# State space: ten of sixteen drives scaled on ScalarE and transposed; expert choice: router weights stationary, 512 tokens moving

## The chip, the cores and the metric

The kernel runs on one core of a Trainium2 chip. The metric is the device time in microseconds (us) of one launch, the median of several runs. Below, PE is TensorE, DVE is VectorE, ACT is ScalarE, POOL is GpSimd and SP is SyncE, which only issues transfers here. Each engine works through its own list of instructions in order; semaphores (`wait_ge` and `then_inc`) tie the lists together.

## What is computed

A network of two layers over 8 batches of 512 tokens with 512 features. Only the two stages of the first layer that the change touches are shown; attention, a gated feed-forward block and a second mixture of experts follow them and are not touched.

```python
def _ssm_forward(x, W_in, W_dt, b_dt, A_log, D):          # D_STATE = 16, DT_RANK = 64
    A = -jnp.exp(A_log)
    dbc = jnp.einsum('bld,od->blo', x, W_in)
    delta_lr, Bm, Cm = jnp.split(dbc, [DT_RANK, DT_RANK + D_STATE], axis=-1)
    delta = jax.nn.softplus(jnp.einsum('blr,dr->bld', delta_lr, W_dt) + b_dt)
    delta_A = jnp.exp(delta[..., None] * A)
    delta_B_x = delta[..., None] * Bm[:, :, None, :] * x[..., None]
    _, h = jax.lax.associative_scan(combine, (delta_A, delta_B_x), axis=1)
    y = jnp.einsum('bldn,bln->bld', h, Cm) + x * D
    return y

def _L0_ffn_ref(x, router_w, router_b, expert_w, expert_b):  # 16 experts
    logits = xf @ router_w + router_b
    S = jax.nn.softmax(logits, axis=-1)
    G, idx = jax.lax.top_k(S.T, k)
    tokens = xf[idx]
    out = jnp.einsum('ekh,hd->ekd', tokens, expert_w) + expert_b
    weighted = G[..., None] * out
    y = jnp.zeros((bs, h), dtype=x.dtype).at[idx.reshape(-1)].add(weighted.reshape(-1, h))

h = _layernorm(x, axis=-1) * (1 + ca) + sa
x = x + ga * _L0_attn_ref(h, ...)        # the state space
h = _layernorm(x, axis=-1) * (1 + cb) + sb
x = x + gb * _L0_ffn_ref(h, ...)         # the expert choice
```

## The kernel before

**State space** (`state_space`). For each batch there are 64 steps, `i = 4 * n + j`, over 16 states `n` and 4 blocks `j` of 128 features. A step is a chain over four engines:

- PE makes the drive, delta times x times B of state n, into one of three PSUM banks `drive_ps` (`drive`, L615). The stationary operands are four blocks of `uT` (delta times x, tokens on the partitions, named `delta_xT` in the profile). The moving operands are diagonal matrices `diag` that hold B of state n. A float32 product of 128 by 128 counts as two matmul instructions in the profile, so one drive is eight.
- ACT makes the decay, exp(delta times A), into a ring of eight (`decay_of`, L408). It may run six to eight steps ahead of the scan.
- DVE scans along the 512 tokens (`scan`, L492).
- POOL multiplies the states by C (`weigh`, L334). PE then adds them up in PSUM over the states by four transposes of 128 by 128, one instruction each (`sum_out`, L625, three steps behind the scan).

POOL also makes the diagonal matrices, one instruction for each state, 16 in a batch (`diag_of`, L325). Drive `i` waits for the scan of step `i - 3`, which frees its bank. Between the steps of batch b each engine does pieces of the preparation (`front`) of batch b + 1. PE turns the normalized tokens (L565), projects them (L572, L591 to L593) and turns `u` (L602). ACT empties each piece out of the one bank `misc_ps` (`turned_x` L376 and L378, `split_dbc` L383 and L385, `rectify` L390 and L391, `soften` L395 and L397, `turned_u` L402). Each piece is tied to a step number written out by hand. PE does not turn the next block of tokens before ACT has emptied the last one.

**Expert choice** (`expert_choice`). For each batch, PE turns the tokens of the next batch (L1058), then computes the 16 router logits of each of four blocks of 128 tokens, and then the expert product `z` of four blocks (`three_pass`, L744 to L746: low times high, high times low, high times high, over four blocks of features). For the logits the tokens are stationary and the 16 columns of the router weights move: 48 products, each with a weight load of 128 columns. ACT takes the turned tokens out of PSUM (`full_of`, L919), DVE rounds them (`high_of`, L961), and POOL takes the difference (`low_of`, L888). DVE adds the router's bias and finds the maximum; ACT's exponential (L928) waits for that and stands behind `full_of` of the next batch in ACT's list.

## Time and profile before

| | |
|---|---|
| median of 3 runs | 3436.61 us (3436.09 to 3439.49) |
| the profiled execution | 3433.26 us, of which its span is 3431.4 us |
| mean granted TensorE clock | 0.911 of full speed |
| state space | about 150 to 1045 us of the span |
| expert choice | about 1045 to 1310 us |
| PE / DVE / ACT / POOL busy | 2862.6 / 2124.3 / 1451.1 / 1607.2 us |

Busy time is what the profile counts as work on an engine, and an engine's idle time is put down to the semaphore that came last. Start times are us from the start of the span. The granted clock is 1.00 at TensorE's 2.4 GHz and 0.50 at its 1.2 GHz; a value between them is a mean over a stretch in which it changed.

### The profile page before, as it was taken

To read this page: it belongs to the slowest core of one execution; us is meant where nothing else is said; L and a number is where in the kernel's file an instruction comes from. 1 tells how busy PE (TensorE), PEld (TensorE's weight loads), DVE (VectorE), ACT (ScalarE), POOL (GpSimd) and SP (SyncE) were. 2 spreads that over 40 slices of the span, in tenths; PEclk is the share of its full clock that TensorE was granted. 3 is DMA by queue.
4 is the path that set the end of the run, shared out by engine and by line. 5 is a ranking of instruction groups with operands and counts; after the bars stand their busy time and mean duration, and the time that the engine had idled before them with its cause. 6 is when DMAs were issued, how large, how long until landed. Compare 5 with 4: busy or idle time off the path is not lost. (4 is left out here: it accounts for less than half of the span.)

```text
span 3431.4 us, 62027 instructions
## 1 busy us (share of the span) xinstructions
PE 2862.6 (83%) x20192; PEld 2414.2 (70%) x20193; DVE 2124.3 (62%) x3454; ACT 1451.1 (42%) x3895; POOL 1607.2 (47%) x1502
## 2 busy tenths in 40 slices
PE   5499989898995992599998999579999999189866
PEld 1388888888894882477777777468888888178655
DVE  2387888778785536588887887334444444334377
ACT  0455545554541100388888888521111111233311
POOL 0399999899994432355554555211111121300043
PEclk8699999999996775799999999789999999599999
DMA  3112221121122311111111110221222221644466
GB/s 150 61 51 75 76 76 43 65 78 52 51 67 98 95 47 61 62 56 46 57 39 57 45 57 35 70 80 52 72 75 71 71 71 44 233 144 164 149 203 205
DMA packets 139896, 283.34 MB, mean 83 GB/s; under 512 B 19472, under 2 KB 21008, under 8 KB 138448
## 3 DMA queue, kind: packets, MB, share of 16 engines
q1 hardware_dynamic: 129376, 246.17, 21.5%
q0 software_dynamic: 10240, 33.56, 3.1%
q8 instruction: 160, 2.62, 0.3%
q14 instruction: 120, 0.98, 0.1%
HBM read 189.04 MB, written 90.64 MB: 82 GB/s over the span
## 5 line engine op out<-in xcount | busy, mean ns | idle before, releaser
L492 DVE TENSOR_TENSOR_SCAN state<-decay,drive_ps 128x512 f32<-128x512 f32 x512 | 611.7, 1211 | 163.7 <-PE drive_ps L615 141.9
L334 POOL TENSOR_TENSOR state_out<-state,c_row 128x512 f32<-128x512 f32 x512 | 653.0, 1296 | 74.4 <-DVE state L492 55.6
L615 PE MATMUL drive_ps<-diag_b,delta_xT 128*128 128x128 f32 x4096 | 549.7, 279 | 10.9 <-issue 5.9
L408 ACT ACTIVATE decay<-delta,a_neg 128x512 f32<-128x512 f32 x512 | 347.7, 716 | 407.8 <-DVE state L492 407.3
L615 PEld LDWEIGHTS drive_ps<-diag_b,delta_xT 128*128 128x128 f32 x4096 | 505.7, 195 | 15.8 <-issue 8.2
L1356 ACT ACTIVATE a_prob<-a_prob,a_top 128x128 f32<-128x128 f32 x1024 | 398.1, 396 | 31.6 <-DVE a_top L1461 31.6
L1292 POOL TENSOR_TENSOR a_prob<-a_prob,a_inv 128x512 f32<-128x512 f32 x256 | 276.0, 1093 | 223.4 <-DVE a_inv L1473 223.4
L625 PE MATMUL y_ps<-ssm_ident,state_out 128*128 128x128 f32 x2048 | 308.9, 277 | 43.7 <-POOL state_out L334 43.4
L625 PEld LDWEIGHTS y_ps<-ssm_ident,state_out 128*128 128x128 f32 x2048 | 234.4, 142 | 87.4 <-POOL state_out L334 64.5
L2405 POOL DMA_INDIRECT m_x<-scratch_sorted_y,m_slots x64 | 71.1, 1111 | 329.3 <-DVE m_slots L2528 319.3
L1468 DVE TENSOR_TENSOR a_prob<-a_mask,a_score 128x512 f32<-128x512 f32 x256 | 168.2, 678 | 61.1 <-PE a_score L1605 56.3
L1356 ACT ACTIVATION_READ_ACCUMULATOR a_prob<-a_prob,a_top 128x1 f32 x1024 | 198.2, 194 | 0.0
L1932 ACT CAST f_a_hi<-f_turned 128x512 fp32r<-128x512 f32 x64 | 34.5, 589 | 376.9 <-PE f_turned L2145 376.9
L744 PE MATMUL a_work<-w_qkv_hi,a_g_lo 128*128 128x512 f32 x384 | 161.5, 421 | 13.6 <-PEq L1553 9.3
L1461 DVE TENSOR_REDUCE a_top<-a_prob 128x4 f32<-128x512 f32 x256 | 168.3, 678 | 0.0
L1566 PE MATMUL a_work<-a_ident,a_prob 128*128 128x128 f32 x1024 | 135.0, 277 | 34.8 <-DVEq L1457 26.3
L1855 POOL TENSOR_SCALAR f_small<-f_ssq 128x1 f32<-128x1 f32 x32 | 10.1, 314 | 319.7 <-ACT f_square L1911 319.7
L746 PE MATMUL a_work<-w_qkv_hi,a_g_hi 128*128 128x512 f32 x384 | 155.7, 406 | 0.0
L745 PE MATMUL a_work<-w_qkv_lo,a_g_hi 128*128 128x512 f32 x384 | 154.6, 403 | 0.0
L1566 PEld LDWEIGHTS a_work<-a_ident,a_prob 128*128 128x128 f32 x1024 | 112.4, 141 | 54.7 <-POOL a_prob L1292 37.8
L325 POOL TENSOR_TENSOR diag_b<-ssm_ident,bT 128x512 f32<-128x512 f32 x128 | 139.6, 1091 | 20.1 <-DVE bT L479 20.1
L1364 ACT COPY a_probT<-a_work 128x512 f32<-128x512 f32 x256 | 132.5, 602 | 8.4 <-PE a_work L1566 8.0
(329 smaller groups left out, 6722.5 us busy)
## 6 DMA issues: line engine op xcount, KB each, us to landing
c_row<-scratch_c_rows SPq DMA_DIRECT2D x128, 256.0 KB, 3.1
m_x<-scratch_sorted_h SPq DMA_DIRECT2D x72, 256.0 KB, 2.6
scratch_sorted_y<-m_y SPq DMA_DIRECT2D x72, 256.0 KB, 2.0
wmod_sb<-in_L_wmod SPq DMA_DIRECT2D x2, 6144.0 KB, 24.4
x_in<-in_x_rows SPq DMA_DIRECT2D x8, 1024.0 KB, 5.7
x_res<-in_x_rows SPq DMA_DIRECT2D x8, 1024.0 KB, 6.4
scratch_x<-x_res SPq DMA_DIRECT2D x8, 1024.0 KB, 5.4
b_x<-scratch_x SPq DMA_DIRECT2D x8, 1024.0 KB, 7.2
```

What stands on the lines that cost most here:

```text
L334: nc.gpsimd.tensor_tensor(out_n[:, i % RING], state[:, i % RING], c_row[:, n % 4], ALU.mult).then_inc(s["out_done"], 1)
L408: nc.scalar.activation(decay[:, i % RING], delta[:, par, j], ACT.Exp, scale=a_neg[:, j, n:n + 1]).then_inc(s["decay_done"], 1)
L492: nc.vector.tensor_tensor_scan(state[:, slot], decay[:, slot], drive_ps[bank_of(i)][:], 0.0, ALU.mult, ALU.add).then_inc(s["scan_done"], 1)
L615: last = nc.tensor.matmul(drive_ps[bank_of(i)][:, t * P:(t + 1) * P], uT[:, par, t, j * P:(j + 1) * P], diag[:, n % 4, t], start=True, sto ...
L625: last = nc.tensor.matmul(y_ps[t][:, j * P:(j + 1) * P], out_n[:, i % RING, t * P:(t + 1) * P], ident[:], start=(i == 0), stop=(i >= UN - ...
L744: nc.tensor.matmul(out, lhs[1], rhs[0], start=start, stop=False)
L746: return nc.tensor.matmul(out, lhs[0], rhs[0], start=False, stop=stop)
L1292: nc.gpsimd.tensor_tensor(prob[:, n], prob[:, n], inv[:, n].rearrange("p (a k) -> p a k", k=1).broadcast_to([P, 4, P]), ALU.mult).then_inc ...
L1356: last = nc.scalar.activation(prob[:, n, k], prob[:, n, k], ACT.Exp, scale=-1.0, bias=top[:, n, k:k + 1], accum_out=sums[:, n, k:k + 1])
L1461: nc.vector.tensor_reduce(top[:, n], prob[:, n], AX.X, ALU.min).then_inc(s["top_done"], 1)
L1468: nc.vector.tensor_tensor(prob[:, n], mask[:].rearrange("p (a k) -> p a k", a=1).broadcast_to([P, 4, P]), score_ps[n % 4][:], ALU.subtract ...
L1566: last = nc.tensor.transpose(out[:, j], src[:, j * P:(j + 1) * P], ident[:])
```

## The change

In the state space, the drives of the ten states with `n % 3 != 0` are made another way. ACT multiplies `uT` by B as a per-token scale, four instructions for each state, into a ring of two (`scale_u`, `u_times_b`); PE then only transposes the result into the drive bank, four instructions instead of eight. The six other states keep their diagonal matrices. ACT's pieces of the preparation are placed four steps earlier, except for `turned_u`. `u` and the temporary of the softplus share one buffer.

In the expert choice, the router's weights are stationary (16 columns) and 512 tokens move, so that 12 products give the logits with experts on the partitions. ACT adds the bias on the way out of PSUM (`rows_of`), and four small transposes behind the first block of `z` turn the logits back. ACT writes the rounded tokens itself, straight from PSUM, so ACT has eight instructions where it had four, and DVE's rounding goes.

```diff
-    u = m.sb("delta_x", [P, KT, SEQ])
+    u = soft
-    diag = m.sb("diag_b", [P, 4, TT, P])
+    diag = m.sb("diag_b", [P, 3, TT, P])
+    u_times_b = m.sb("u_times_b", [P, 2, TT, DM])
+    SCALED = [n for n in range(NSTATE) if n % 3]
+    DIAGONAL = [n for n in range(NSTATE) if n % 3 == 0]
+    def used(b, states, ring, n):
+        k = states.index(n) - ring
+        return b * UN + (states[k] + 1 - (NSTATE if k < 0 else 0)) * KT
...
         def diag_of(b, par, n):
+            if n not in DIAGONAL:
+                return
...
+        def scale_u(b, par, n, tt):
+            if n not in SCALED:
+                return
+            k = SCALED.index(n)
+            if k == 0 and tt == 0:
+                act.wait_ge(s["uT_done"], (b + 1) * TT)
+                act.wait_ge(s["bT_done"], b + 1)
+            if tt == 0:
+                at_least(act, s["drive_full"], used(b, SCALED, 2, n))
+            nc.scalar.mul(u_times_b[:, k % 2, tt], uT[:, par, tt], bT[:, par, tt, n:n + 1]).then_inc(s["scaled_done"], 1)
...
                 decay_of(b, par, i)
+                if i // KT + 1 < NSTATE:
+                    scale_u(b, par, i // KT + 1, i % KT)
                 if more:
-                    if i in (10, 12, 14, 16):
-                        turned_x(b + 1, 1 - par, (i - 10) // 2)
-                    if i == 21:
+                    if i in (6, 8, 10, 12):
+                        turned_x(b + 1, 1 - par, (i - 6) // 2)
+                    if i == 17:
                         split_dbc(b + 1)
-                    if i in (27, 29, 31, 33):
+                    if i in (23, 25, 27, 29):
...
+            if j == 0 and n in SCALED:
+                pe.wait_ge(s["scaled_done"], (b * len(SCALED) + SCALED.index(n) + 1) * TT)
...
+                if n in DIAGONAL:
+                    last = nc.tensor.matmul(out, uT[:, par, t, cols], diag[:, DIAGONAL.index(n) % 3, t], start=True, stop=True)
+                else:
+                    last = nc.tensor.transpose(out, u_times_b[:, SCALED.index(n) % 2, t, cols], ident[:])
...
+                nc.scalar.activation(h_hi[:, par, j], turn_ps[j % 2][:], ACT.Identity, scale=mod[:, 4, j:j + 1],
+                                     bias=mod[:, 3, j:j + 1]).then_inc(s["hi_done"], 1)
                 nc.scalar.activation(full[:, j], turn_ps[j % 2][:], ACT.Identity, scale=mod[:, 4, j:j + 1],
                                      bias=mod[:, 3, j:j + 1]).then_inc(s["full_done"], 1)
+        def rows_of(b):
+            act.wait_ge(s["rows_full"], b + 1)
+            at_least(act, s["logit_full"], b)
+            nc.scalar.activation(by_row[:], rows_ps[:], ACT.Identity, bias=rb[:]).then_inc(s["rows_done"], 1)
...
-            for t in range(TT):
-                tok = slice(t * P, (t + 1) * P)
-                for k in range(KT):
-                    last_mm = three_pass(nc, logit_ps[:, t], (h_hi[:, par, k, tok], h_lo[:, par, k, tok]),
-                                         (rw_hi[:, k], rw_lo[:, k]), k == 0, k == KT - 1)
-                last_mm.then_inc(s["logit_full"], 1)
+            for k in range(KT):
+                last_mm = three_pass(nc, rows_ps[:], (rw_hi[:, k], rw_lo[:, k]), (h_hi[:, par, k], h_lo[:, par, k]),
+                                     k == 0, k == KT - 1)
+            last_mm.then_inc(s["rows_full"], 1)
...
+                if t == 0:
+                    pe.wait_ge(s["rows_done"], b + 1)
+                    at_least(pe, s["sub_done"], b)
+                    hold(pe, s["pause_pe"])
+                    for q in range(TT):
+                        last_mm = nc.tensor.transpose(logit_ps[:, q], by_row[:, q * P:(q + 1) * P], ident[0:E0, 0:E0])
+                    last_mm.then_inc(s["logit_full"], 1)
```

**ACT at the start of batch 0 of the state space.** Before, eleven decays stand in a row ahead of the first turned tokens:

```order
L402 COPY delta_xT<-misc_ps 128x512 x4
L408 ACTIVATE decay<-delta,a_neg 128x512 x11
L376 ACTIVATE hT<-misc_ps,mod_now 128x512
L378 ACTIVATE gated_h<-misc_ps,mod_now 128x512
L408 ACTIVATE decay<-delta,a_neg 128x512 x2
```

In the changed kernel each decay has a scaling of `uT` (L424) behind it. These are the last rows ahead of the first turned tokens, and the rows behind them:

```order
L430 ACTIVATE decay<-delta,a_neg 128x512
L424 ACTIVATE u_times_b<-delta_xT,bT 128x512
L430 ACTIVATE decay<-delta,a_neg 128x512
L424 ACTIVATE u_times_b<-delta_xT,bT 128x512
L387 ACTIVATE hT<-misc_ps,mod_now 128x512
L389 ACTIVATE gated_h<-misc_ps,mod_now 128x512
L430 ACTIVATE decay<-delta,a_neg 128x512
L424 ACTIVATE u_times_b<-delta_xT,bT 128x512
```

The first turned tokens move from behind the eleventh decay to behind the seventh, with seven scalings ahead of them.

**PE over the first drives of batch 0.** Each drive counts four matmuls here. Before, all of them are products with the diagonal matrices:

```order
L615 MATMUL drive_ps<-diag_b,delta_xT 128x128 x16
L565 MATMUL misc_ps<-ssm_ident,x_norm 128x128 x4
L615 MATMUL drive_ps<-diag_b,delta_xT 128x128 x8
L565 MATMUL misc_ps<-ssm_ident,x_norm 128x128 x4
L615 MATMUL drive_ps<-diag_b,delta_xT 128x128 x8
```

In the changed kernel the four drives of state 0 stay products, and from the fifth on they are transposes of `u_times_b`:

```order
L643 MATMUL drive_ps<-diag_b,delta_xT 128x128 x16
L589 MATMUL misc_ps<-ssm_ident,x_norm 128x128 x4
L645 MATMUL drive_ps<-ssm_ident,u_times_b 128x128 x8
L589 MATMUL misc_ps<-ssm_ident,x_norm 128x128 x4
L645 MATMUL drive_ps<-ssm_ident,u_times_b 128x128 x8
```

No drive changed its place; only the way in which it is made changed.

**PE at the router of batch 0 of the expert choice.** Before, behind the turned tokens of batches 0 and 1 stand 48 products whose moving operand has 16 columns, of which these are the first:

```order
L1058 MATMUL b_turn<-b_ident,b_xn 128x128 x32
L744 MATMUL b_logit_ps<-b_rw_hi,b_h_lo 128x16
L745 MATMUL b_logit_ps<-b_rw_lo,b_h_hi 128x16
L746 MATMUL b_logit_ps<-b_rw_hi,b_h_hi 128x16
L744 MATMUL b_logit_ps<-b_rw_hi,b_h_lo 128x16
```

In the changed kernel 12 such rows of 512 columns stand there, then `z` of the first block, and behind it the logits turned back (L1115):

```order
L1088 MATMUL b_turn<-b_ident,b_xn 128x128 x32
L773 MATMUL b_rows_ps<-b_h_hi,b_rw_lo 16x512
L774 MATMUL b_rows_ps<-b_h_lo,b_rw_hi 16x512
L775 MATMUL b_rows_ps<-b_h_hi,b_rw_hi 16x512
...
L775 MATMUL b_z_ps<-b_ew_hi,b_h_hi 128x512
L1115 MATMUL b_logit_ps<-b_ident,b_logit_rows 128x16 x4
L773 MATMUL b_z_ps<-b_ew_hi,b_h_lo 128x512
```

The logits reach DVE's PSUM tile behind the first quarter of `z` instead of ahead of it.

## Rows read from the trace of the kernel before

**Rows 1.** State space: us, busy (x) of PE, PEld, DVE, ACT, POOL; clock, DMA
```profile
150.00:1045.00 895.00, 816.15 (x6660) 757.97 (x6659) 719.18 (x694) 463.34 (x720) 823.06 (x677) 0.98 0.19 62
```

**Rows 2.** Costliest groups of instructions: busy us, mean ns, idle before them by releaser
```profile
L492 DVE TENSOR_TENSOR_SCAN state<-decay,drive_ps 128x512 f32<-128x512 f32 x512 | 611.7, 1211 | 163.7 <-PE drive_ps L615 141.9
L334 POOL TENSOR_TENSOR state_out<-state,c_row 128x512 f32<-128x512 f32 x512 | 653.0, 1296 | 74.4 <-DVE state L492 55.6
L325 POOL TENSOR_TENSOR diag_b<-ssm_ident,bT 128x512 f32<-128x512 f32 x128 | 139.6, 1091 | 20.1 <-DVE bT L479 20.1
```

**Rows 3.** Waits in the state space: us in total, times, longest
```profile
PE misc_ps L565 <- ACT gated_h L378: 21.7, 14, 2.9
```

**Rows 4.** DVE in order of time, batch 2: start, us, line [idle before]
```profile
379.22 2.45 DVE L505 TENSOR_TENSOR x_res<-x_res,y_ps 128x512 f32<-128x512 f32 x4
...
435.81 3.43 DVE L492 TENSOR_TENSOR_SCAN state<-decay,drive_ps 128x512 f32<-128x512 f32 x3
...
491.26 2.46 DVE L505 TENSOR_TENSOR x_res<-x_res,y_ps 128x512 f32<-128x512 f32 x4
```

**Rows 5.** POOL in order of time, end of batch 2
```profile
484.11 4.96 POOL L334 TENSOR_TENSOR state_out<-state,c_row 128x512 f32<-128x512 f32 x4
```

**Rows 6.** ACT in order of time: the first decays, and one pair of steps of batch 2
```profile
148.55 6.26 ACT L408 ACTIVATE decay<-delta,a_neg 128x512 f32<-128x512 f32 x10
...
423.59 0.71 ACT L408 ACTIVATE decay<-delta,a_neg 128x512 f32<-128x512 f32 x1
...
427.29 0.71 ACT L408 ACTIVATE decay<-delta,a_neg 128x512 f32<-128x512 f32 x1
```

**Rows 7.** PE in order of time, the last steps of the state space
```profile
1035.80 0.60 PE L625 MATMUL y_ps<-ssm_ident,state_out 128*128 128x128 f32 x4
1036.24 1.06 PE L615 MATMUL drive_ps<-diag_b,delta_xT 128*128 128x128 f32 x8
1037.13 1.24 PE L625 MATMUL y_ps<-ssm_ident,state_out 128*128 128x128 f32 x8
...
1042.61 1.12 PE L625 MATMUL y_ps<-ssm_ident,state_out 128*128 128x128 f32 x4 [0.57 <-POOL state_out L334]
```

**Rows 8.** PE in order of time, around a pause in batch 7
```profile
948.40 2.84 PE L615 MATMUL drive_ps<-diag_b,delta_xT 128*128 128x128 f32 x24
953.14 4.54 PE L615 MATMUL drive_ps<-diag_b,delta_xT 128*128 128x128 f32 x24 [1.89 <-DVE state L492]
```

**Rows 9.** TensorE by stretch: start:end, us, PE busy (x), granted clock, DMA
```profile
952.00:956.00 4.00, 2.86 (x16) 0.73 0.34 80
1042.00:1043.00 1.00, 0.43 (x3) 0.81 0.00 0
1168.00:1169.00 1.00, 1.00 (x11) 0.95 1.02 319
1182.00:1183.00 1.00, 1.00 (x5) 0.72 0.00 0
```

**Rows 10.** DVE reading the logits: min/median/max ns, first and last start
```profile
L983 DVE TENSOR_TENSOR b_logit<-b_logit_ps,b_rb x8: 214/214/216, 1109.3 to 1294.2; 128x64 f32<-128x64 f32 x8
```

**Rows 11.** PE and ACT in order of time, one batch of the expert choice
```profile
1162.65 0.39 PE L745 MATMUL b_z_ps<-b_ew_lo,b_h_hi 128*128 128x512 f32 x1
1162.88 0.39 PE L746 MATMUL b_z_ps<-b_ew_hi,b_h_hi 128*128 128x512 f32 x1
1165.69 2.98 ACT L919 ACTIVATE b_full<-b_turn,b_mod 128x512 f32<-128x512 f32 x4
1167.61 0.26 PE L744 MATMUL b_logit_ps<-b_rw_hi,b_h_lo 128*128 128x16 f32 x1
...
1176.67 0.78 PE L744 MATMUL b_z_ps<-b_ew_hi,b_h_lo 128*128 128x512 f32 x1
1177.25 0.63 PE L745 MATMUL b_z_ps<-b_ew_lo,b_h_hi 128*128 128x512 f32 x1
1177.67 0.63 PE L746 MATMUL b_z_ps<-b_ew_hi,b_h_hi 128*128 128x512 f32 x1
```

More of the change, by code:

```diff
@@ L425, in step @@
                 decay_of(b, par, i)
+                if i // KT + 1 < NSTATE:
+                    scale_u(b, par, i // KT + 1, i % KT)
                 if more:
-                    if i in (10, 12, 14, 16):
-                        turned_x(b + 1, 1 - par, (i - 10) // 2)
-                    if i == 21:
+                    if i in (6, 8, 10, 12):
+                        turned_x(b + 1, 1 - par, (i - 6) // 2)
+                    if i == 17:
                         split_dbc(b + 1)
-                    if i in (27, 29, 31, 33):
-                        rectify(b + 1, 1 - par, (i - 27) // 2)
-                    if i in (28, 30, 32, 34):
-                        soften(b + 1, (i - 28) // 2)
+                    if i in (23, 25, 27, 29):
+                        rectify(b + 1, 1 - par, (i - 23) // 2)
+                    if i in (24, 26, 28, 30):
+                        soften(b + 1, (i - 24) // 2)
                     if i in (49, 52, 55, 58):
@@ L609, in drive @@
                 pe.wait_ge(s["uT_done"], (b + 1) * TT)
-            if j == 0:
-                pe.wait_ge(s["diag_done"], b * NSTATE + n + 1)
+            if j == 0 and n in DIAGONAL:
+                pe.wait_ge(s["diag_done"], b * len(DIAGONAL) + DIAGONAL.index(n) + 1)
+            if j == 0 and n in SCALED:
+                pe.wait_ge(s["scaled_done"], (b * len(SCALED) + SCALED.index(n) + 1) * TT)
             before = {0: -3, 1: 0, 2: -1, UN - 1: UN - 2}.get(i, i - 2)
@@ L614, in drive @@
             for t in range(TT):
-                last = nc.tensor.matmul(drive_ps[bank_of(i)][:, t * P:(t + 1) * P], uT[:, par, t, j * P:(j + 1) * P],
-                                        diag[:, n % 4, t], start=True, stop=True)
+                out, cols = drive_ps[bank_of(i)][:, t * P:(t + 1) * P], slice(j * P, (j + 1) * P)
+                if n in DIAGONAL:
+                    last = nc.tensor.matmul(out, uT[:, par, t, cols], diag[:, DIAGONAL.index(n) % 3, t], start=True, stop=True)
+                else:
+                    last = nc.tensor.transpose(out, u_times_b[:, SCALED.index(n) % 2, t, cols], ident[:])
             last.then_inc(s["drive_full"], 1)
@@ L829, in _ @@
         for dst, src in ((ident[:], d["ident"]), (same_e[:], d["same_e"]), (before[:], d["before"]),
-                         (rb[:], d["L0_rb"].partition_broadcast(P)), (eb[:], d["L0_eb"].partition_broadcast(P)),
+                         (rb[:], d["L0_rb"].rearrange("(e a) -> e a", a=1)), (eb[:], d["L0_eb"].partition_broadcast(P)),
                          (rw[:], d["L0_rw"].rearrange("(k p) n -> p k n", p=P))):
-            sp.dma_start(dst, src).then_inc(s["const_in"], 16)
+            with nc.allow_non_contiguous_dma("a few constants"):
+                sp.dma_start(dst, src).then_inc(s["const_in"], 16)
         for b in (0, 1):
@@ L955, in norm @@
                                         ALU.mult).then_inc(s["norm_done"], 1)
-        def high_of(b, par):
-            at_least(dve, s["z_full"], (b - 1) * TT)
-            for j in range(KT):
-                dve.wait_ge(s["full_done"], b * KT + j + 1)
-                nc.vector.tensor_copy(h_hi[:, par, j], full[:, j]).then_inc(s["hi_done"], 1)
         def step(b, par, last):
@@ L971, in step @@
                 front(b + 2, par)
-            if last is None or last < BATCH - 1:
-                high_of(b + 1, 1 - par)
             if last is None or last < BATCH - 2:
```

40 lines of the change are left out of this document (21 added, 19 removed).

## Prediction, made before the changed kernel was run

> **What bounds the kernel now.** I read four views in this order: the busy time by stretch, the costliest groups with the idle time before them, the chain of instructions in order of time for one batch, and the granted clock around two pauses. The chain that ended last shows only the last stage, so the two stages of this change have to be read by their own waits.
>
> State space. In its 895 us POOL is busy 823, PE 816, DVE 719 and ACT 463 [rows 1]. The reader should see two engines close to full, a third waiting for them, and one with 430 us to spare. DVE's scans were preceded by 163.7 us of idle time, 141.9 of it until PE had the drive, and POOL's products by 74.4, mostly until DVE had the scan [rows 2]. In the back half of a batch POOL runs without a gap, four products in 4.96 us, 1.24 each [rows 5]. So PE bounds some steps, through DVE, and POOL the others. A batch takes 491.26 - 379.22 = 112.0 us [rows 4].
>
> Expert choice. A batch takes (1294.2 - 1109.3)/7 = 26.4 us [rows 10]. PE is its bound: the 48 router products take from 1167.61 to 1176.67, 9.1 us, and `z` follows at once [rows 11]. Only the turning at its start has a hole, because ACT comes to it at 1165.69, 2.6 us after `z` of the batch before ended (1162.88 + 0.23) [rows 11].
>
> **State space, part by part.**
>
> PE. A transposed group of four starts at 1035.80, a drive at 1036.24 and the next group at 1037.13 [rows 7]: a drive by products costs 0.89 us of PE, four transposes cost 0.44. 8 batches x 40 drives x 0.45 = 144 us go; 816 becomes 672.
>
> POOL. Ten of 16 diagonal matrices go: 80 x 1.09 = 87 us [rows 2]; 823 becomes 736. That is now the highest load.
>
> ACT. 320 scalings come. The trace has no such instruction. The nearest row is the decay, the same size from and to SBUF with a scale for each partition: ten in 6.26 us, 0.63 each [rows 6]; the bounds are 0.5 and 0.72. I take 0.63: 320 x 0.63 = 202, and 463 becomes 665. On average this fits into ACT's slack, but not everywhere. One pair of steps with `rectify` and `soften` takes 427.29 - 423.59 = 3.70 us [rows 6]; two scalings make it 4.96. DVE wants two scans (3.43/3 = 1.14 each when nothing holds it [rows 4]) and an addition, about 3.0 us. Over the four such pairs of a batch ACT falls 4 x 1.96 = 7.8 us behind, out of a lead of at most six steps, 6.8 us, which the scalings before it have already worn down. I let 2 us of it reach DVE in each of the seven batches that prepare another: 14 us. The bounds are 0 and 8 a batch.
>
> The pieces placed four steps earlier. PE stood 21.7 us waiting for ACT to empty a turned block [rows 3]. ACT came to it only behind its tenth decay, which waits for a scan; now it comes behind the sixth. That wait is part of DVE's 141.9 and is not counted twice. The shared buffer of `u` and the softplus adds no wait: the temporary is written again only behind the next batch's projections, which PE issues after it has turned `u`. The ring of three diagonals serves six states, so it is looser than four for 16.
>
> DVE has nothing added or removed, but it becomes the engine to follow. Busy 719 holds scans at a mean of 1.21; back to back they take 1.14, so 719 - 512 x 0.07 = 683 is the least. With about half of them back to back it is 702. Its idle time without the waits on PE was 895 - 719 - 142 = 34; I keep it, since it holds the first batch's start and the pauses where the program loops. Waits on PE that stay: a step with a product costs PE 0.89 + 0.44 = 1.33 against DVE's 1.14, so 24 x 0.19 = 4.6 us a batch, 36 in all. The preparation pieces have to fit into the scaled steps, which leave 1.14 - 0.88 = 0.26 each. Sum: 702 + 34 + 36 + 14 = 786, a stage of 786 instead of 895: -109, rounded to -110. It lies 50 above POOL's load, so POOL does not decide on its own; POOL's own bound would be 736 and some waits.
>
> Two alternatives are weighed here, because the new drives keep PE on transposes alone for eight steps at a time. The trace has one such stretch. From 1037.13 to the end PE has only transposes, four each 1.22 us [rows 7], and the clock fell in the stretch 1042 to 1043, at 1042.6 by its mean of 0.81 [rows 9], 4.6 us after the last product had ended. In batch 7 the products ended at about 951.1 (24 of them from 948.40 at 0.11 each), PE stood still until 953.14 [rows 8], and the clock fell at 953.9 (0.73 over 952 to 956 [rows 9]), 2.8 us after the products, although new ones had begun by then. Sparse transposes held the clock longer than a short pause between products did, so I read them as work for the clock. In the changed kernel eight, not four, stand in each 1.2 us. The clock stays, in my forecast.
>
> The Trainium skill, "TensorE: Matmul & The Clock Gate", section "Part 4: PE-mode transpose", says that full clock "doesn't engage" for the transpose mode, as it does not count as a busy engine in the same way. By that rule this change would put PE at 1.2 GHz in its scaled steps; the first rival has the time. The trace speaks against the rule as far as its one stretch goes.
>
> **Expert choice.** The router becomes 12 products of 512 columns: 0.23 us each at full clock (1162.65 to 1162.88), 0.42 at half (1177.25 to 1177.67) [rows 11], so 2.7 us, or 5.1, for 9.1. The turning gets longer. ACT, 0.21 us sooner since DVE's bias addition is gone [rows 10], now needs two instructions of about 0.7 for each block [rows 11]. PE's fourth block waits for four of them, so the router starts about 2.4 + 2.8 + 0.4 = 5.6 us after `z` ended, against 4.5 now: +1.1. Four small transposes: +0.3. DVE's rounding and POOL's difference are not on PE's way: they are for the batch after.
>
> The clock. At present it falls at 1168.95, in the router's narrow products, although PE has no gap there, and is back at 1182.56, 5.9 us after the first `z` product of 1176.67 [rows 9, 11]. So about 14 products of `z` cost 0.42 instead of 0.23: 2.7 us. Now the wide products begin at the router. If the clock still falls in the hole ahead of it, it is back at most 5.9 us after the router's start, and 2.7 us are lost in router and `z` together; if it does not, none. So a batch changes by -9.06 + 2.7 + 1.1 + 0.3 - 2.7 = -7.7 at best and -5.0 if the clock always falls. I take -5.3, nearer the case in which it falls, since the hole stays: 8 x -5.3 = -42. The first batch starts up about 1 us later, as its `full_of` has eight instructions; the constants ACT now waits for land well before the first turned block.
>
> **The sum.** 3433.26 - 110 - 42 = 3281 for an execution like the profiled one. That execution was 3.35 us under the median of 3436.61, so the median of the changed kernel is 3285.
>
> **The rivals.**
>
> *Slower: the clock falls in the transposed drives.* A scaled step then costs PE 2 x 0.88 = 1.76 us. With 40 of them, 24 product steps at 1.33 and the rest of PE's batch (816/8 - 64 x 1.33 = 17), a batch is 70 + 32 + 17 = 119 against 112: +56 over eight, less the 42 of the expert choice: +14, 3450. It turns into a loss when a batch passes 112 + 42/8 = 117.3, so from about 38 of the 40 scaled steps at half clock. For it speaks that the clock did fall in the last transposes; against it, that these were half as dense and held it 4.6 us.
>
> *ACT sets the pace.* A scaling costs 0.72 or the lead is gone when `rectify` comes; then 8 us of each batch reach DVE instead of 2: +42, 3327. For it speaks the count of four pairs above; against it, that PE's projections slow the scans there too and give ACT time, and that ACT has states 6 and 9 without scalings around them.
>
> *POOL's load is all that is left.* ACT and PE hide, and the stage is 736 + 15 for its start: -144; the clock holds in the expert choice, 8 x -7 = -56. Together -200, 3237. For it speaks POOL without a gap in the back half [rows 5].
>
> **Chances and range.** Forecast (3255 to 3305) 0.50; ACT 0.22; POOL 0.17; clock 0.06; the rest, among it a scaling that PE waits for in each state, 0.05. From 3235 to 3335 no more than 2 in 10 is left out. About 0.2% (7 us) is what a measurement of this kernel can tell. Of the named cases only the clock's ends slower; some of it, partial, would end within 0.2%. Faster 0.92, same 0.02, slower 0.06.
>
> **What would show it.** State space: a batch near 98 us between two additions of `y` (112 now); POOL busy about 735, ACT about 665; DVE's waits on PE near 40 and some on ACT's decay in the steps with `rectify`; the 21.7 us on `gated_h` nearly gone; the clock still near 0.98. Expert choice: about 21 us a batch, no narrow products, the clock's mean above 0.71. The prediction is wrong if the clock in the state space is well below 0.95, if a scaling takes over 0.72 us, or if the idle time before the drives names `u_times_b`.

## The result, and the profile after

| | before | changed |
|---|---|---|
| median on the same chip, 4 runs each | 3438.05 us (3436.09 to 3445.89) | 3293.8 us (3290.42 to 3296.79) |
| ratio, with its 95% interval | | 0.9579 (0.9567 to 0.9592) |
| span of the profiled execution | 3431.4 us | 3292.1 us |
| mean granted TensorE clock | 0.911 | 0.915 |

The changed kernel takes 144 us less; 3285 had been forecast, 9 us below the median. That it came so near is in part luck: the two halves of the forecast were off by more than that, in opposite directions, the state space giving less and the expert choice more. The state space, from the first scan to the last store of `x_res`, went from 895 to 810 us. That is -85, where -110 stood in the sum. The expert choice, from that store to the last probabilities, went from 250.1 to 193.4 us: -57 for -42. From there to the end of the span it is 2137 us for 2135.

The row that answers to [rows 1]: us, busy (x) of PE, PEld, DVE, ACT, POOL, then clock and DMA.

```profile
150.00:960.00 810.00, 700.24 (x5383) 612.80 (x5382) 710.28 (x694) 644.65 (x1041) 745.30 (x599) 0.98 0.21 68
```

PE's load fell by 116 us and ACT's rose by 181. The clock stands at 0.98, as in [rows 1]. POOL is busy 745 of 810 us. DVE, with 710, idles for 100. The groups that answer to [rows 2], and the new ones (busy us, mean ns, idle before them by releaser):

```profile
L516 DVE TENSOR_TENSOR_SCAN state<-decay,drive_ps 128x512 f32<-128x512 f32 x512 | 599.6, 1205 | 88.3 <-PE drive_ps L643 63.7 <-POOL state_out L345 10.2 <-PE drive_ps L645 8.6
...
L521 DVE TENSOR_SCALAR skip_out<-gated_h,skip_d 128x512 f32<-128x512 f32 x32 | 40.2, 1257 | 0.0
...
L345 POOL TENSOR_TENSOR state_out<-state,c_row 128x512 f32<-128x512 f32 x512 | 656.3, 1314 | 68.2 <-DVE state L516 45.8
...
L424 ACT ACTIVATE u_times_b<-delta_xT,bT 128x512 f32<-128x512 f32 x320 | 228.0, 713 | 5.9 <-PE drive_ps L645 5.8
```

DVE waited for drives 72.3 us (63.7 + 8.6), where it had been 141.9. Nearly all of that is ahead of drives still made by products (L643), hardly any ahead of the transposed ones (L645). The wait of [rows 3] shrank but did not go (us in total, times, longest):

```profile
PE misc_ps L589 <- ACT gated_h L389: 14.5, 9, 3.3
```

One batch on DVE, answering to [rows 4], from one addition of `y` to the next:

```profile
362.50 2.46 DVE L529 TENSOR_TENSOR x_res<-x_res,y_ps 128x512 f32<-128x512 f32 x4
...
371.55 3.70 DVE L521 TENSOR_SCALAR skip_out<-gated_h,skip_d 128x512 f32<-128x512 f32 x1
...
398.01 2.55 DVE L516 TENSOR_TENSOR_SCAN state<-decay,drive_ps 128x512 f32<-128x512 f32 x2 [2.29 <-PE drive_ps L643]
402.35 1.22 DVE L516 TENSOR_TENSOR_SCAN state<-decay,drive_ps 128x512 f32<-128x512 f32 x1 [1.79 <-PE drive_ps L643]
...
464.45 2.46 DVE L529 TENSOR_TENSOR x_res<-x_res,y_ps 128x512 f32<-128x512 f32 x4
```

A batch takes 464.45 - 362.50 = 101.95 us; it was 112.0, and 98 had been forecast. Two waits of one place make 4.1 us of it. They belong to the four drives of state 6. ACT and PE show where they come from:

```profile
394.37 0.67 ACT L402 ACTIVATE delta<-misc_ps,b_dt 128x512 f32<-128x512 f32 x1
...
399.15 0.67 ACT L402 ACTIVATE delta<-misc_ps,b_dt 128x512 f32<-128x512 f32 x1
```

```profile
393.40 1.06 PE L643 MATMUL drive_ps<-diag_b,delta_xT 128*128 128x128 f32 x8
395.09 0.49 PE L615 MATMUL misc_ps<-dbc_hi,w_dt_hi 64*128 64x512 f32 x1 [0.64 <-ACT delta L402]
...
396.92 1.06 PE L643 MATMUL drive_ps<-diag_b,delta_xT 128*128 128x128 f32 x8
...
399.88 0.50 PE L615 MATMUL misc_ps<-dbc_hi,w_dt_hi 64*128 64x512 f32 x1 [0.57 <-ACT delta L402]
```

PE may project the next block of delta only when ACT has emptied the one bank. ACT now does so every 4.78 us (394.37 to 399.15), since two decays, two scalings, `rectify` and `soften` stand between. PE is in order, so the drive behind the projection is late: 3.5 us lie between two drives (393.40 to 396.92), for the 1.14 of a scan. Only 0.8 of them is standing: the first drive takes 0.89 and the projection starts at 395.09. The other 2.7 are PE's own work, a drive by products, a projection and two additions to `y` between two scans.

In the expert choice, the row answering to [rows 10] gives 19.7 us a batch ((1154.0 - 1016.2)/7) for 26.4:

```profile
L1018 DVE TENSOR_TENSOR b_logit<-b_logit_ps,b_top x8: 224/224/226, 1016.2 to 1154.0; 128x64 f32<-128x64 f32 x8
```

One batch of it on PE, then ACT and DVE, answering to [rows 11]:

```profile
1056.22 0.40 PE L775 MATMUL b_z_ps<-b_ew_hi,b_h_hi 128*128 128x512 f32 x1
1056.45 1.03 PE L1088 MATMUL b_turn<-b_ident,b_xn 128*128 128x128 f32 x8
1059.56 0.66 PE L1088 MATMUL b_turn<-b_ident,b_xn 128*128 128x128 f32 x4 [2.08 <-ACT b_full L955]
1060.90 1.11 PE L1088 MATMUL b_turn<-b_ident,b_xn 128*128 128x128 f32 x4 [0.68 <-ACT b_full L955]
1061.67 0.78 PE L773 MATMUL b_rows_ps<-b_h_hi,b_rw_lo 128*16 128x512 f32 x1
...
1065.50 0.39 PE L773 MATMUL b_z_ps<-b_ew_hi,b_h_lo 128*128 128x512 f32 x1
```

```profile
1058.06 0.78 ACT L953 ACTIVATE b_h_hi<-b_turn,b_mod 128x512 fp32r<-128x512 f32 x1
...
1057.51 0.23 DVE L1018 TENSOR_TENSOR b_logit<-b_logit_ps,b_top 128x64 f32<-128x64 f32 x1
```

The router starts 5.2 us after `z` ended (1056.45 to 1061.67) and takes 3.8 us with its 12 products, part of them at half clock. The clock, by stretch, answering to [rows 9]:

```profile
1059.00:1060.00 1.00, 0.44 (x4) 0.42 (x4) 1.00 (x2) 1.00 (x2) 0.00 (x0) 1.00 0.13 51
1060.00:1061.00 1.00, 0.32 (x4) 0.10 (x2) 1.00 (x3) 1.00 (x3) 0.00 (x0) 0.68 1.00 387
1061.00:1062.00 1.00, 1.00 (x5) 0.90 (x6) 0.72 (x5) 1.00 (x2) 0.08 (x1) 0.50 1.06 358
...
1063.00:1064.00 1.00, 1.00 (x4) 0.38 (x3) 0.33 (x1) 0.52 (x1) 1.00 (x2) 0.62 0.96 260
```

It fell in the hole ahead of the router and was back before the router ended: 3.4 us at half. In the kernel before it was 13.7 us (1168.90 to 1182.56; the prediction has 1168.95).

### The profile page after: what moved, and what is told of

Its sections match the earlier page's. It is cut to its first block and busy times, and to the rows that moved or that the text cites. A ratio compares the mean times of both kernels' runs of the same rounds, so it can differ in the third digit from the quotient of the medians.

```text
span 3292.1 us, 59218 instructions
## 1 busy us (share of the span) xinstructions
PE 2698.4 (82%) x18656; PEld 2202.7 (67%) x18657; DVE 2090.2 (63%) x3414; ACT 1657.0 (50%) x4255; POOL 1525.5 (46%) x1422
## 5 line engine op out<-in xcount | busy, mean ns | idle before, releaser
L345 POOL TENSOR_TENSOR state_out<-state,c_row 128x512 f32<-128x512 f32 x512 | 656.3, 1314 | 68.2 <-DVE state L516 45.8
L516 DVE TENSOR_TENSOR_SCAN state<-decay,drive_ps 128x512 f32<-128x512 f32 x512 | 599.6, 1205 | 88.3 <-PE drive_ps L643 63.7
L430 ACT ACTIVATE decay<-delta,a_neg 128x512 f32<-128x512 f32 x512 | 355.3, 715 | 79.6 <-DVE state L516 79.2
L654 PE MATMUL y_ps<-ssm_ident,state_out 128*128 128x128 f32 x2048 | 317.4, 282 | 50.5 <-POOL state_out L345 40.3
L424 ACT ACTIVATE u_times_b<-delta_xT,bT 128x512 f32<-128x512 f32 x320 | 228.0, 713 | 5.9 <-PE drive_ps L645 5.8
L645 PE MATMUL drive_ps<-ssm_ident,u_times_b 128*128 128x128 f32 x1280 | 201.6, 283 | 25.5 <-ACT u_times_b L424 13.3
L643 PE MATMUL drive_ps<-diag_b,delta_xT 128*128 128x128 f32 x1536 | 206.3, 278 | 6.3 <-issue 3.9
L643 PEld LDWEIGHTS drive_ps<-diag_b,delta_xT 128*128 128x128 f32 x1536 | 188.9, 194 | 9.5 <-issue 4.8
L645 PEld LDWEIGHTS drive_ps<-ssm_ident,u_times_b 128*128 128x128 f32 x1280 | 154.7, 146 | 35.3 <-DVE state L516 15.5
```

What stands on the lines that cost most here:

```text
L345: nc.gpsimd.tensor_tensor(out_n[:, i % RING], state[:, i % RING], c_row[:, n % 4], ALU.mult).then_inc(s["out_done"], 1)
L424: nc.scalar.mul(u_times_b[:, k % 2, tt], uT[:, par, tt], bT[:, par, tt, n:n + 1]).then_inc(s["scaled_done"], 1)
L430: nc.scalar.activation(decay[:, i % RING], delta[:, par, j], ACT.Exp, scale=a_neg[:, j, n:n + 1]).then_inc(s["decay_done"], 1)
L516: nc.vector.tensor_tensor_scan(state[:, slot], decay[:, slot], drive_ps[bank_of(i)][:], 0.0, ALU.mult, ALU.add).then_inc(s["scan_done"], 1)
L643: last = nc.tensor.matmul(out, uT[:, par, t, cols], diag[:, DIAGONAL.index(n) % 3, t], start=True, stop=True)
L645: last = nc.tensor.transpose(out, u_times_b[:, SCALED.index(n) % 2, t, cols], ident[:])
```

## The experiments

"The changed kernel" is the one above, at 0.9579 of the kernel before. Each ratio is against runs of the kernel before on the same chip. Intervals are 0.0012 to 0.0018 to either side, so two ratios can be told apart when they are some 0.0026 apart, 9 us; nearer than that the traces have to decide.

**Each half alone.** The old `expert_choice` with the new `state_space`, and the reverse.

> The changed state space with the expert choice of before. If the two parts are independent, as I read the two traces, this takes the state space's part alone: the stage went from 895.5 to 810.1 us between its first scan and its last store, so about -85 us against before. If the state space's shorter stage also helped the stage behind it (clock, transfers), it would be more than -90; if the whole gain of the expert choice hung on the new state space, -139.

> The changed expert choice with the state space of before. Independent parts: about -57 us against before, with 19.7 us a batch instead of 26.4, and the state space at 112 us a batch. If the two parts interact, the two gains do not add up to the 139 us between the two profiled spans.

Measured: the new state space alone 3346.34 us, 0.9746 (0.9730 to 0.9762), -87.7; the new expert choice alone 3382.04, 0.9850 (0.9833 to 0.9868), -52.0. Together that is -139.6, for the -144 of the whole change, so within the noise the halves add up, and each carries its own error: 22 short, and 10 too much.

**The pieces at their old places.**

```diff
-                    if i in (6, 8, 10, 12):
-                        turned_x(b + 1, 1 - par, (i - 6) // 2)
-                    if i == 17:
+                    if i in (10, 12, 14, 16):
+                        turned_x(b + 1, 1 - par, (i - 10) // 2)
+                    if i == 21:
...
```

`rectify` and `soften` go back by four steps as well.

> The changed kernel with ACT's pieces of the preparation at their old places (turned tokens behind decays 10, 12, 14 and 16, and so on). My prediction gave the earlier places the end of 21.7 us of waiting of PE for the turned blocks, which was within DVE's waits. If the earlier places matter, PE's waits on the emptied blocks go from 14.5 back to 25 us or more, ACT's pieces come later still behind the scalings, and the kernel is 15 to 40 us slower than the changed one. If they don't, it is within 7 us.

Measured: 3403.16 us, 0.9914 (0.9897 to 0.9930), 0.0335 or 115 us above the changed kernel. This is the largest effect of the study. This kernel is only 30 us faster than the one before, and the expert choice alone is worth 52. So ten scaled states with the pieces left where they were make the state space slower than before, by about 20 us. Its stage ends at 1064. Its waits in the stretch 150 to 960, the whole stage as in [rows 1], and a piece of it on PE:

```profile
DVE state L516 <- PE drive_ps L643: 107.7, 73, 5.4
...
DVE state L516 <- PE drive_ps L645: 62.9, 33, 5.4
...
PE misc_ps L589 <- ACT gated_h L389: 46.0, 21, 5.8
```

```profile
150.00:1064.00 914.00, 737.57 (x5384) 641.27 (x5384) 704.39 (x696) 655.80 (x1042) 745.74 (x599) 0.93 0.20 61
```

```profile
398.17 1.11 PE L589 MATMUL misc_ps<-ssm_ident,x_norm 128*128 128x128 f32 x4 [3.89 <-ACT gated_h L389]
399.08 1.91 PE L645 MATMUL drive_ps<-ssm_ident,u_times_b 128*128 128x128 f32 x8
```

ACT comes to the turned block behind its decays and their scalings. PE stands 3.89 us on it, the drives behind it are late, and so are the scans on which ACT's next decays wait. I read this as a loop over three engines, where the chain of [rows 3] had cost 21.7 us with ACT half idle. Over the whole stage DVE waits 175.0 us for drives (112.1 and 62.9), where it was 72.3. The clock is part of it: it averages 0.93 here for 0.98. In the piece shown it fell at 396.4, in PE's standstill, and was back at 406.7, so the eight transposes at 399.08 take 1.91 us, where such eight took 1.04 at full clock at 393.24. How much of the 115 us is the clock and how much the waits is not separated.

**More and fewer scaled states.** `n % 3` becomes `n % 2` (eight scaled), `n % 4` (twelve) and `n % 8` (fourteen; there `turned_u` is also three steps earlier).

> The changed kernel with 8 of 16 states scaled (the odd ones). PE gets 64 drives by products back, 64 x 0.45 = 29 us, POOL gets 16 matrices more, 17 us, ACT has 64 scalings fewer, 39 us. If PE's product steps set the pace of DVE, as I now hold, it is 8 to 25 us slower than the changed kernel. If ACT does, it is faster.

> The changed kernel with 12 of 16 states scaled (all but 0, 4, 8 and 12). PE and POOL have 29 and 17 us less, ACT 39 us more (685 of about 805). If the product steps alone set the pace it is 5 to 15 us faster than the changed kernel. With 14, ACT stood 116 us waiting for drives to free its ring of two, and the kernel was 50 us slower, so the ring, not ACT's load, may decide from the third scaled state in a row on: then it is 10 to 30 us slower.

> The changed kernel with 14 of 16 states scaled (only states 0 and 8 keep their diagonal matrices), and ACT's four copies of the turned u three steps earlier, which the longer chain of scaled states needs. PE then has no drive by products for 28 steps, about 40 us, at a time. Theory 1 (transposes count as work for the clock): the granted clock in the state space stays at 0.95 or more. Theory 2 (the rule of the skill that they do not): the clock falls to half within some us of each such stretch and the stage's mean is 0.7 or less, and the kernel is slower than before. For the time, theory 1 says that ACT is now too full (128 scalings more, 0.61 us each, 78 us, on a load of 645 of 810), so it is 0 to 40 us slower than the changed kernel, not faster.

Measured: eight 3305.63 us, 0.9620 (0.9604 to 0.9637); twelve 3312.46, 0.9644 (0.9628 to 0.9660); fourteen 3343.22, 0.9730 (0.9713 to 0.9746). Ten is best of the four, with 14, 22 and 52 us to the others. With fourteen, PE's load over its whole stage (150 to 1012) is 685.61 us, the lowest of the four, and yet the stage is the longest. The first pair of rows shows what DVE and ACT waited for in the stretch 150 to 960; the second answers the slower rival:

```profile
DVE state L516 <- PE drive_ps L645: 116.8, 72, 4.9
ACT u_times_b L424 <- PE drive_ps L645: 116.5, 59, 6.5
```

```profile
439.00:470.00 31.00, 22.37 (x178) 18.98 (x176) 29.17 (x34) 25.23 (x42) 30.83 (x26) 1.00 0.13 43
...
L654 PE MATMUL y_ps<-ssm_ident,state_out 128*128 128x128 f32 x86 | 13.4, 277 | 3.2 <-POOL state_out L345 2.8
L645 PE MATMUL drive_ps<-ssm_ident,u_times_b 128*128 128x128 f32 x84 | 12.8, 275 | 1.1 <-DVE state L516 1.1
L626 PE MATMUL misc_ps<-ssm_ident,softplus_tmp 128*128 128x128 f32 x16 | 2.6, 286 | 4.3 <-ACT delta_xT L413 4.2
```

From 438.1 to 470 us PE did nothing but transposes (the three groups are all it had), and the granted clock was 1.00 from 439 on. So transposed drives alone do not bring the clock down. The Trainium skill, "TensorE: Matmul & The Clock Gate", section "Part 4: PE-mode transpose", would have it at half there; here the trace disagrees.

The clock does not stay up in the whole stage with fourteen, though: its mean is 0.92, which neither theory had (0.95 or more, 0.7 or less). In batch 2 it fell in or close behind pauses of PE: at 381.2, after PE had waited 2.25 us for ACT's turned block, and at 418.8, in a wait of 3.06 us for `rectify`. With the pieces at their old places it even came back after nothing but transposes: between 389.2 and 408.7 PE had no other work, and the clock rose at 406.7.

What costs is, as I read the 116.5 us, the ring of two: with scaled states in a row, state n + 1 is scaled into the buffer that the drives of state n - 1 have to leave first, and ACT is behind with its decays when that happens. No run has a wider ring, and in the same stretch PE also waits 34.5 us for `rectify` and 29.3 for the turned `u`, so the ring's own share is not shown.

**Half the scaling.** ACT scales half of the columns in all but the first eight of the 320 instructions; the other half of the drives keeps old data, so the result is wrong.

```diff
+            width = DM if isinstance(b, int) and b == 0 and k < 2 else DM // 2
-            nc.scalar.mul(u_times_b[:, k % 2, tt], uT[:, par, tt], ...
+            nc.scalar.mul(u_times_b[:, k % 2, tt, 0:width], uT[:, par, tt, 0:width], ...
```

> The changed kernel with only the first 256 of the 512 features scaled by B, so half of the scaling is left out (the drives of the other features keep old values); PE's work is the same. It takes about 0.27 x 310 = 84 us from ACT and nothing from any other engine. If ACT's load is what keeps the stage 24 us above my sum (through PE's waits on u_times_b, on the emptied pieces and so on), the kernel gets 15 to 35 us faster than the changed one. If PE's product steps and DVE's own work set the pace, it gets less than 7 us faster.

Measured: 3285.33 us, 0.9569 (0.9552 to 0.9586), not distinguishable from the changed kernel. ACT's load fell by 62.6 us and DVE's waits on products only from 63.7 to 60.5; the stage's last store came 7.1 us sooner. ACT's load as such is not what is left. The two waits at state 6 show it best. PE now stands 0.21 us at the first projection, and DVE still waits 1.86 and 1.37 us, 3.2 of the 4.1 us of before:

```profile
391.89 0.49 PE L616 MATMUL misc_ps<-dbc_hi,w_dt_hi 64*128 64x512 f32 x1 [0.21 <-ACT delta L402]
...
394.81 2.55 DVE L517 TENSOR_TENSOR_SCAN state<-decay,drive_ps 128x512 f32<-128x512 f32 x2 [1.86 <-PE drive_ps L644]
398.73 1.22 DVE L517 TENSOR_TENSOR_SCAN state<-decay,drive_ps 128x512 f32<-128x512 f32 x1 [1.37 <-PE drive_ps L644]
```

Over the seven batches that prepare another, the waits at this place fall from 28.2 to 22.2 us, while PE's standing for `rectify` falls from 8.0 to 0.6. So about 6 of the 28 us come from ACT, and the rest is PE's own work in these steps.

```profile
150.00:960.00 810.00, 697.17 (x5382) 609.41 (x5381) 709.47 (x696) 582.01 (x1041) 745.30 (x601) 0.98 0.22 70
...
L517 DVE TENSOR_TENSOR_SCAN state<-decay,drive_ps 128x512 f32<-128x512 f32 x512 | 599.6, 1205 | 84.3 <-PE drive_ps L644 60.5 <-PE drive_ps L646 9.6 <-POOL state_out L345 9.3
```

**The skip products two steps later.** In the changed kernel one skip product of a batch took 3.70 us (371.55 above), inside a stretch in which POOL had no gap:

```profile
366.27 8.70 POOL L345 TENSOR_TENSOR state_out<-state,c_row 128x512 f32<-128x512 f32 x7
```

```diff
-                if i in (10, 11, 18, 19):
-                    skip_of(b, par, (10, 11, 18, 19).index(i))
+                if i in (12, 13, 18, 19):
+                    skip_of(b, par, (12, 13, 18, 19).index(i))
```

> The changed kernel with DVE's first two skip products behind scans 12 and 13 instead of 10 and 11. In the changed kernel the one behind scan 10 takes 3.7 us where it takes 0.46 alone, because it starts in the middle of seven POOL products without a gap; all 32 take 40.2 us where they took 25.1. If DVE's own work is what the batch runs on in its front half, and two steps later POOL has gaps (it waits for DVE there), the mean goes from 1257 to about 800 ns and the kernel gets 8 to 15 us faster. If the front half is bound by PE instead, the mean falls and the time stays within 4 us.

Measured: 3297.43 us, 0.9597 (0.9581 to 0.9613); no gain. DVE's load fell by the 8 us that were to be had, and its waits ahead of drives rose by 6.6 (69.9 + 9.0 for 72.3). A faster DVE arrives earlier at drives that are not there.

```profile
150.00:960.00 810.00, 702.56 (x5381) 614.24 (x5380) 702.39 (x693) 643.88 (x1041) 745.25 (x599) 0.97 0.22 68
...
L516 DVE TENSOR_TENSOR_SCAN state<-decay,drive_ps 128x512 f32<-128x512 f32 x512 | 599.9, 1205 | 96.2 <-PE drive_ps L643 69.9 <-POOL state_out L345 11.6 <-PE drive_ps L645 9.0
```

**Other states with products.** If PE's steps are too full where a product meets a projection, the product can be given to another state.

```diff
-    SCALED = [n for n in range(NSTATE) if n % 3]
-    DIAGONAL = [n for n in range(NSTATE) if n % 3 == 0]
+    SCALED = [n for n in range(NSTATE) if n not in (0, 3, 7, 9, 12, 15)]
+    DIAGONAL = [n for n in range(NSTATE) if n in (0, 3, 7, 9, 12, 15)]
```

> The six states with products are 0, 3, 7, 9, 12, 15 in place of 0, 3, 6, 9, 12, 15; nothing else changes, so every engine has the same work. In the changed kernel's trace two scans of each of the seven batches that prepare another wait 2.29 and 1.79 us for a drive of state 6, whose eight-column-block products (0.89 us) share PE's steps with two delta projections. Theory A (what is left of DVE's waits is PE pieces that fall into product steps, not ACT's pace and not the product's 0.19 us): these two waits mostly go, DVE's idle time before scans falls from 88 to about 65, and the kernel takes 15 to 28 us less than the changed one, ratio to the kernel before 0.950 to 0.954. Theory B (ACT's four pairs with rectify and soften set that place): ACT has the same work there, the waits move to state 7 or stay, and the ratio is 0.957 to 0.960.

> The states with products are 0, 4, 7, 9, 13, 15, so that also the four projections behind the turned block, and the last turned u, meet transposed drives. Theory A: the waits of 0.67, 0.25 and 0.47 us near these projections go as well: another 5 to 10 us less than with 7 alone, ratio 0.947 to 0.952. Theory B (ACT sets the pace): states 1, 2 and 3 are now scaled one behind another while ACT also turns x, 12 pairs of decay and scaling at 1.22 us and four turned blocks at 1.4 against DVE's 12 scans of 1.2, so ACT falls 5 us behind in each batch and some of it reaches DVE: ratio 0.957 or more, and DVE's idle time names decay or the transposed drives.

Measured: with 7 in place of 6, 3300.26 us, 0.9604 (0.9589 to 0.9619); with 4, 7 and 13, 3303.5, 0.9612 (0.9597 to 0.9627). Theory A's time did not come: the waits ahead of products shrank by 27 us, as it said, and those ahead of transposed drives grew by 34. The waits of the first, in the stretch 150 to 960:

```profile
DVE state L516 <- PE drive_ps L645: 42.9, 36, 2.7
...
DVE state L516 <- PE drive_ps L643: 37.0, 50, 5.4
ACT u_times_b L424 <- PE drive_ps L645: 25.9, 18, 4.0
```

The expectation was also wrong in saying that ACT has the same work there: ACT scales one state ahead, so a scaled state 6 puts four scalings just in front of `rectify`, and a state 7 with products takes four out of its middle. PE's standing for `rectify` grew from 8.0 to 14.9 us, and in batch 2 a standstill of 2.13 us there was followed by 3.4 us at half clock (394.9 to 398.3). So this run exchanges one cause for the other, and does not by itself say how the 28 us at state 6 divide; the run with half the scaling does.

**The logits through SBUF.** In the changed kernel the subtraction of the maximum reads PSUM.

```diff
-            nc.vector.reduce_max(top[:], logit_ps[:], AX.X).then_inc(s["top_done"], 1)
+            nc.vector.tensor_copy(logit[:], logit_ps[:]).then_inc(s["logit_done"], 1)
+            dve.wait_ge(s["logit_done"], b + 1)
+            nc.vector.reduce_max(top[:], logit[:], AX.X).then_inc(s["top_done"], 1)
...
-            nc.vector.tensor_tensor(logit[:], logit_ps[:], top[:]...
+            nc.vector.tensor_tensor(logit[:], logit[:], top[:]...
```

> Expert choice: the logits are first copied from PSUM to SBUF by DVE, and maximum and subtraction read the copy, as in the kernel before. The state space is untouched. In the kernel before the subtraction from SBUF took 1.00 us beside POOL; in the changed kernel the one from PSUM takes 0.23 and ACT begins to turn 1.6 instead of 2.6 us after the last z product. Theory A (this is where the expert choice gained more than forecast): the copy adds about 0.3 and the subtraction grows by up to 0.8, ACT starts about 1 us later in each batch, and the kernel takes 6 to 12 us more than the changed one, ratio 0.959 to 0.962. Theory B (the surplus came from the clock alone, which returned sooner): no more than 2 us change, ratio 0.957 to 0.9585.

Measured: 3300.14 us, 0.9606 (0.9591 to 0.9621), 9 us above the changed kernel, as theory A has it.

```profile
L1020 DVE TENSOR_TENSOR b_logit<-b_logit,b_top x8: 999/1001/1032, 1018.1 to 1164.4; 128x64 f32<-128x64 f32 x8
```

The subtraction takes 1.00 us instead of 0.22, and a batch 20.9 us instead of 19.7. The 1.2 us are not the subtraction's 0.8 alone: the copy adds 0.2, and the mean clock over the seven batches is 0.89, where the changed kernel has 0.93, as the hole ahead of the router is longer.

**Rounding back on DVE.** The other half of ACT's turning: one instruction for each block.

```diff
-                nc.scalar.activation(h_hi[:, par, j], turn_ps[j % 2][:], ACT.Identity, ...
...
+        def high_of(b, par):
+            at_least(dve, s["z_full"], (b - 1) * TT)
+            for j in range(KT):
+                dve.wait_ge(s["full_done"], b * KT + j + 1)
+                nc.vector.tensor_copy(h_hi[:, par, j], full[:, j]).then_inc(s["hi_done"], 1)
```

> Expert choice: ACT evacuates each turned block with one instruction (full), DVE rounds it to the high part and POOL's difference waits for that, so the two ACT instructions of 0.78 us a block become one. The state space is untouched. The prediction charged the second instruction with 1.1 us a batch, since PE's fourth block waits for ACT. Theory A (that price is right: ACT paces the turning): the turned blocks come 0.7 us sooner each from the second on, the router starts 1.5 to 2 us sooner, and the kernel takes 8 to 14 us less than the changed one, ratio to the kernel before 0.954 to 0.956. Theory B (a rival: the rounding is then the last thing before the router, since DVE comes to it only behind its own work and takes 0.7 to 1.1 us for each block beside POOL): the last rounding ends no sooner than ACT's did, and the ratio is 0.957 to 0.961.

Measured: 3281.39 us (3278.89 to 3284.42), 0.9553 (0.9540 to 0.9566), 9 us less than the changed kernel and the fastest version of this study. A batch takes (1143.7 - 1014.8)/7 = 18.4 us. The rows are that of the logits, then the seven batches together, then two of PE, DVE's roundings and the next block of `z`:

```profile
L1025 DVE TENSOR_TENSOR b_logit<-b_logit_ps,b_top x8: 224/224/226, 1014.8 to 1143.7; 128x64 f32<-128x64 f32 x8
...
1015.00:1144.00 129.00, 113.86 (x536) 81.97 (x536) 79.52 (x153) 23.84 (x39) 77.36 (x63) 1.00 0.32 102
...
1035.40 1.32 PE L1095 MATMUL b_turn<-b_ident,b_xn 128*128 128x128 f32 x8 [1.51 <-ACT b_full L953]
1036.48 0.47 PE L773 MATMUL b_rows_ps<-b_h_hi,b_rw_lo 128*16 128x512 f32 x1
...
1038.15 1.46 DVE L1001 CAST b_h_hi<-b_full 128x512 fp32r<-128x512 f32 x4
...
1046.65 0.50 PE L773 MATMUL b_z_ps<-b_ew_hi,b_h_lo 128*128 128x512 f32 x1 [1.07 <-DVE b_z L1019]
```

PE now has one pause of 1.51 us ahead of the router where it had 2.08 and 0.68, and the router's products follow each other by 0.23 us from its second on. The clock is 1.00 over all seven batches, where it was 0.93: with the shorter hole it stays up. So the 9 us are the shorter turning and the clock together; the expectation had only the turning. DVE's four roundings, 1.46 us, come out from under PE's work: they are for the batch after. A new wait of 1.07 us for DVE's addition to `z` is the price.

## Why the prediction came out as it did

**What bounds the kernel.** Right: DVE's idle time ahead of drives was what the state space had to give. It fell from 141.9 to 72.3 us.

**PE's saving.** Right in rate: four transposes follow each other by 0.44 us, eight product instructions by 0.89. PE's busy time is 700, not 672. Part of the 28 us is the counted end of each group (0.60 us for a group that lasts 0.44), which shows when a pause follows; the rest stays open.

**POOL and ACT.** POOL is at 745 for 736; its products by C take 3 us more in all than before (656.3 for 653.0), and the rest stays open. ACT is at 645 for 665; a scaling costs 0.61 us from start to start, for 0.63.

**DVE's account, the step that failed.** It was 702 busy + 34 idle + 36 waits on PE + 14 through ACT = 786. Measured in the 810 us: 710 busy, 28 idle otherwise, and 72.3 waits on drives in place of 50. Waits are 22 over, busy time is 8 over and other idle time 6 under: together the 24 by which the stage missed.

- *The waits on PE that stay* is the term that was mis-sized. It counted 0.19 us for each product step and nothing for the preparation: that "has to fit into the scaled steps", and I did not look at which steps it stands in. Two projections of delta stand between the four product drives of state 6. There DVE waits 4.1 us in each of seven batches, 28 in all, and with half the scaling 3.2 of the 4.1 remain.
- *ACT's lateness reaching DVE* was put at 2 us in each of seven batches, 14. The four pairs were priced rightly, 4.96 us for 4.78 measured. But it does not arrive at the decays, where I looked for it: DVE waits 0.7 us for decays in the whole stage. What arrives goes through PE, as the projection waits for `rectify`, and half the scaling takes back only 0.9 us a batch of it, 6 in all. So this term was not too small.
- *The earlier pieces* stand outside these 24 us. They were costed at no more than the 21.7 us of [rows 3], as part of DVE's waits, and undoing them costs 115 us. A price read from an engine that is half idle did not hold once ACT was loaded. The forecast was saved by counting the move as done: it took the chain as loose, which it is only with the move.

DVE's 8 us of busy time are the skip products, 40.2 us for 25.1, beside POOL without a gap; the scans gave back 12 (611.7 to 599.6), where 17 had been expected. As the later skip products show, these 8 us are not on the path by themselves.

**The expert choice.** The router's price (2.7 us, or 5.1 at half clock) held: 3.8, part of it at half. The turning was put at 5.6 us, and is 5.2, but by another way than written: ACT starts not 0.21 but 1.0 us sooner after `z` (1.6 for 2.6), since the subtraction no longer reads SBUF beside POOL. The clock came back after 3.4 us at half in the batch shown, inside the router; I had allowed up to 5.9 us from its start. A batch changed by -6.7 for -5.3. The run with the logits in SBUF gives back 1.2 us a batch, with its copy and its clock in that. The start-up and the first batch together took 54.5 us for 62.9, -8.4 where the forecast had -4.3 (-5.3 for the batch, and 1 us lost at the start).

**The rivals.** *The clock falls in the transposed drives*: excluded for the changed kernel, by 0.98 in the stage, and by 31 us of transposes alone at 1.00. Where PE stood long (the pieces at their old places, fourteen scaled states), the clock did fall, and the transposed drives behind the pause paid for it; the prediction had no such case. *POOL's load is all that is left* (736 + 15): the stage is 59 us above that. *ACT sets the pace*: its mechanism is there, at a small price: with half the scaling the stage is 7.1 us shorter, where the rival had 42. The run with half the scaling and the one with products on state 7 show that neither engine alone holds the stage: PE's full steps remain when ACT is relieved, and ACT makes PE stand longer when its scalings come just ahead of `rectify`. Which of the remaining 44 us of waits belong to the loop's pauses and which to other steps with products stays open.

## What to carry to other kernels

Before moving work onto an engine that has slack, follow every short hand-over that this engine makes for others: here halving the added scalings gained nothing that could be measured, while moving the places where one shared bank is emptied was worth 115 us. Where an in-order engine waits in a side task, its main task waits too, so the side task's place in the order is part of the change: the same scaled drives with their neighbours four steps later are worth 115 us less. Count the steps one by one for each engine: an average load of 700 in 810 us did not show the two places where PE had 2.7 and 2.3 us of work for a scan of 1.14. Look at the clock behind each pause, as a pause may cost more than its own length. And of two equal ways to feed an operation, try the one in PSUM when another engine keeps SBUF busy.

## What the hardware showed

- A DVE product by a scalar, 128x512, SBUF to SBUF, took 0.46 us (376.30, batch 2) and 3.70 us beside POOL's seven products without a gap. The subtraction of 128x64, beside a POOL product of 1.26 us, took 1.00 us from SBUF and 0.22 from PSUM.
- Thirty-one microseconds of nothing but transposes kept TensorE at 1.00, with PE busy 22.37 of them.
- A standstill of 3.89 us in batch 2 (the pieces at their old places) was followed by half clock from 396.4 to 406.7 us, in which eight transposes took 1.91 us instead of 1.04. PE had only transposes from 389.2 until the clock came back.
- Over seven batches of the expert choice the granted clock was 0.76 before, 0.93 in the changed kernel, 0.89 with the logits in SBUF, and 1.00 with the rounding on DVE, where PE's one pause ahead of the router was 1.51 us.
